# A graph layer on one core: node steps three iterations behind the edge steps instead of four, and the product of the edge shares in the iteration of its own edge step

### What is the reference?

```python
def ref(h, w, src, dst, W1, b1, W2, b2, U1, c1, U2, c2):
    msg_in = jnp.concatenate([h[src], h[dst], w[:, None]], axis=1)
    msg = jax.nn.relu(msg_in @ W1 + b1) @ W2 + b2
    agg = jax.ops.segment_max(msg, dst, num_segments=n)
    deg = jax.ops.segment_sum(jnp.ones((dst.shape[0],), jnp.int32), dst, num_segments=n)
    agg = jnp.where((deg > 0)[:, None], agg, jnp.zeros((), h.dtype))
    upd_in = jnp.concatenate([h, agg], axis=1)
    return jax.nn.relu(upd_in @ U1 + c1) @ U2 + c2

x = _layernorm(x + ref(x, edge_weight, src, dst, ...))
```

### What does the change do?

DELAY, the number of iterations by which node steps run behind edge steps, goes from 4 to 3. On TensorE the edge share of step i moves from iteration i + 1 (between the message product and the first node update) to iteration i (behind the second node product). On ScalarE the copy of its rows and their store move from iteration i + 1 (ahead of the biased maximum) to iteration i (behind the second relu and the first square root).

```diff
--- before.py
+++ after.py
@@ -21,7 +21,7 @@
     J = NB // P
     assert -(-N // NB) == STEPS
     R = 4
-    DELAY = 4
+    DELAY = 3
     CH = -(-E // (P * P))
     EP = CH * P * P
     ROWS = STEPS * EB
@@ -634,7 +634,7 @@
 
             def iteration(i, u):
                 node, node_next = at(i, u, -DELAY), at(i, u, 1 - DELAY)
-                edge_next, edge_past = at(i, u, 1), at(i, u, -1)
+                edge_next = at(i, u, 1)
                 if isinstance(i, int) and R * i + u == 1:
                     cuts()
                 if real(i, u):
@@ -644,11 +644,11 @@
                     node_hidden(*node, 0)
                 if real(i, u):
                     messages(i, u)
-                if real(*edge_past):
-                    edge_share(*edge_past)
                 if real(*node):
                     node_updates(*node, 0)
                     node_hidden(*node, 1)
+                if real(i, u):
+                    edge_share(i, u)
                 if real(*edge_next):
                     transpose_edges(*edge_next)
                 if real(*node_next):
@@ -734,15 +734,15 @@
                 if real(*node):
                     node_rows_T(*node, 1)
                     node_relu(*node, 0)
-                if real(*edge_past):
-                    if isinstance(i, int) and R * i + u == 1:
-                        act.wait_ge(tables_ok, 3)
-                    share_rows(*edge_past)
                 if real(i, u):
                     biased_max(i, u)
                 if real(*node):
                     node_relu(*node, 1)
                     root(*node, 0)
+                if real(i, u):
+                    if isinstance(i, int) and R * i + u == 0:
+                        act.wait_ge(tables_ok, 3)
+                    share_rows(i, u)
                 if real(*edge_next):
                     edge_rows_T(*edge_next)
                 if real(*node_next):
```

### Where does the old version spend its time?

The page is one execution under the profiler, slowest core; times in us unless marked ns, Lnnn a source line. Parts: engine busy times, 40 slices in busy tenths (PEclk is TensorE's granted clock), DMA queues, the critical chain, the costliest instruction groups (busy, mean ns, idle before and its releaser), DMA issues.

```text
span 1179.6 us, 27771 instructions
## 1 busy us (share of the span) xinstructions
PE 1106.2 (94%) x6733; PEld 854.8 (72%) x6832; DVE 944.7 (80%) x3311; ACT 585.8 (50%) x1276; POOL 775.8 (66%) x799
## 2 busy tenths in 40 slices
PE   2579999999999999999999999999999999999972
PEld 1457777777777777777777777777777777777762
DVE  3468888888888888888888888888888888888884
ACT  1145555555555555555555555555555555555531
POOL 6777777777776676776777776766766767764000
PEclk9899999999999999999999999999999999999997
DMA  5158787878877877777878778778778787787551
GB/s 167 47 149 220 230 225 231 235 220 232 240 214 228 238 208 231 225 219 234 219 219 237 219 222 236 213 226 233 224 220 233 214 232 221 222 234 211 167 166 57
DMA packets 266765, 248.36 MB, mean 211 GB/s; under 512 B 37163, under 2 KB 204102, under 8 KB 266735
## 3 DMA queue, kind: packets, MB, share of 16 engines
q1 hardware_dynamic: 187789, 169.39, 49.7%
q0 software_dynamic: 25088, 51.43, 15.9%
q10 hardware_dynamic: 53858, 27.21, 8.0%
HBM read 169.50 MB, written 78.41 MB: 210 GB/s over the span
## 4 chain that ended last, share of the span: by engine, by line
PE 91%; DVE 3%; DMA 1%; issue 1%; ACT 1%; SPq 1%; POOL 0%; ACTq 0%; DVEq 0%
PE pZn L631 16%; PE pHn L618 14%; PE pHn L615 14%; PE pAU L608 7%; PE pM L599 7%; PE pXdH L593 7%; PE pXdH L595 7%; PE pXn L585 7%; PE pXs L576 4%; PE pXdH L576 4%; PE pXdH L592 2%; PE pZn L629 2%; PE pZn L568 1%; DMA agw<-agu_d 1%; DMA agu_d<-agu 0%
## 5 line engine op out<-in xcount | busy, mean ns | idle before, releaser
L438 POOL DMA_INDIRECT xs<-in_x_dram,gi x392 | 376.8, 961 | 182.5 <-issue 111.6
L438 POOL DMA_INDIRECT xd<-in_x_dram,gi x392 | 391.9, 1000 | 119.6 <-issue 118.0
L618 PEld LDWEIGHTS pHn<-lm,agw 128*128 128x128 f32 x1568 | 206.8, 192 | 94.1 <-issue 94.1
L975 DVE TENSOR_SCALAR on<-on,mv,rstd 128x128 f32<-128x128 f32 x784 | 226.7, 366 | 7.1
L719 ACT ACTIVATE hn<-pHn,c1c 128x512 f32<-128x512 f32 x196 | 134.7, 687 | 167.5 <-PE pHn L618 164.1
L631 PE MATMUL pZn<-u,hn 128*128 128x128 f32 x1568 | 206.6, 275 | 8.8 <-ACT hn L719 3.9
L631 PEld LDWEIGHTS pZn<-u,hn 128*128 128x128 f32 x1568 | 206.0, 192 | 7.2
L618 PE MATMUL pHn<-lm,agw 128*128 128x128 f32 x1568 | 207.5, 275 | 0.0
L615 PE MATMUL pHn<-xnT,u1a 128*128 128x512 f32 x392 | 201.3, 595 | 0.0
L956 DVE TENSOR_TENSOR on<-pZn,xn 128x512 f32<-128x512 f32 x196 | 134.8, 688 | 72.1 <-PE pZn L631 70.7
L933 DVE TENSOR_TENSOR_SCAN agg<-mk,agg,pM 128x512 f32<-128x512 bf16 x97 | 124.1, 1280 | 74.1 <-PE pM L599 74.1
(11 more groups left out here) (102 smaller groups left out, 1085.3 us busy)
## 6 DMA issues: line engine op xcount, KB each, us to landing
agw<-agu_d SPq DMA_DIRECT2D x784, 64.5 KB
xn<-in_x_dram SPq DMA_DIRECT2D x98, 512.0 KB, 5.6
out_dram<-on SPq DMA_DIRECT2D x97, 512.0 KB
agu_d<-agu ACTq DMA_DIRECT2D x98, 258.0 KB
mk<-mask_d SPq DMA_DIRECT2D x98, 128.0 KB
xs<-in_x_dram,gi POOLq DMA_INDIRECT x392
xd<-in_x_dram,gi POOLq DMA_INDIRECT x392
w<-wpart_d SPq DMA_DIRECT2D x98, 9.0 KB
```

The costliest lines, as they stand in the source:

```text
L438: pool.indirect_dma_start(rows[:, u, j, :], None, x[:, :], bass.IndirectOffsetOnAxis(ap=gi[:, u, k, j:j + 1], axis=0)).then_inc(gathered[u ...
L618: last = nc.tensor.matmul(pHn[:, :].rearrange("p (g j q) -> p j g q", j=G, q=P // G)[:, j], agw[:, u, b * G + j, 0:D], lm[:, b * G + j, :] ...
L975: last = nc.vector.tensor_scalar(z[:, g, :], z[:, g, :], mv[:, b, g, 0:1], rstd[:, b, g:g + 1], ALU.subtract, ALU.mult)
```

### How fast was the old version?

| | |
|---|---|
| median of 3 runs | 1179.8 us (1179.67 to 1181.22) |
| the profiled execution, its own time | 1181.45 us |
| its span in the profile | 1179.6 us |
| TensorE (PE) busy | 1106.2 us, 94% of the span |
| VectorE (DVE) busy | 944.7 us, 80% |
| GpSimd (POOL) busy | 775.8 us, 66% |
| ScalarE (ACT) busy | 585.8 us, 50% |
| chain of waits that ended last | PE 91%, DVE 3% |
| HBM traffic | 210 GB/s over the span |

### What was predicted before the run?

TensorE was taken to bound the kernel where the change acts. A relu stall of 8 us in the body plus about 0 at the ends made it 8 us slower: 1187.5 us, range 1180 to 1199.

### Did it help?

Run time went up by 2.3%.

| | before | after |
|---|---|---|
| median, us | 1180.51 (1179.67 to 1181.71) | 1206.68 (1205.06 to 1212.09) |
| ratio, with its 95% interval | 1 | 1.0229 (1.0193 to 1.0265) |
| span of the profiled execution, us | 1179.6 | 1210.3 |

The kernel became 26 us slower; 1187.5 us was predicted, with a range of 1180 to 1199. The profiled execution after is the slowest of its four runs (1212.09 us), so some of what it shows is larger than in a typical run.

What follows compares the result with a forecast made beforehand.

Steps and rivals of the forecast that it cites:

- the relu would come into the open: On TensorE, with the edge share moved behind, the first node update is next at 604.41 and finds its relu unfinished until 604.44.
- Its size: Stall of the node update for its relu on TensorE: 0.08 us an iteration, over some 95 iterations 8 us.
- late windows would stay a tail risk: Edge store leaves ScalarE some 3 us later in the iteration; late windows would stall VectorE, raising the time towards 1200.
- nothing is gained at the ends: Start and end of the kernel: -8.9 + 11.15 - 3 + 1 us, about 0.
- The way to a faster kernel: Relu still in time, and the start gives back a whole 7.4 us edge-only iteration: 1174.6 us; chance of faster 0.13.

### Why was the prediction right in direction and far too small?

The main cause of the 26 us is the new place of the edge share, from behind the message product to behind the second node product. With it alone, and the node steps four iterations behind as before, the kernel took 1204.62 us, against 1206.68 for the whole change. TensorE now meets the first relu of the node step unfinished in every iteration: with that delay 93 iterations took 15.0 us longer than before. The three edge-only iterations at the start took 8.9 us longer. In the kernel with the whole change, with window loads that read other rows and wait for no store the kernel took 1197.89 us; with the bias product of the update, which doesn't read the relu's result, issued ahead of the wait for it as well, 1182.87, 15.0 us less.

The second cause is late windows, and it came with the shorter delay. Edge stores now go out 8.2 us sooner after their edge step, but the node steps that read them come 11.15 us sooner. With window loads that wait for no store the changed kernel took 1197.89 us instead of 1206.68, 8.8 us less. By these times, without that wait the shorter delay would have been a gain of 6.7 us (1204.62 to 1197.89); the late windows ate it. With the old order and the shorter delay alone, one run took 1572.39 us. With both causes removed, 1.9 us are left over the kernel before (1182.87 against 1180.97, measured beside it).

- **That the relu would come into the open: right.** The prediction read it from the profile before: the relu ran from 603.75 to 604.44, the message product was through at 604.41, and only the edge share stood between them and the update. In the changed kernel the update waits in every regular iteration, and so it does with the delay back at four, where the regular iteration is 11.32 us too.
- **Its size: missed by half.** 0.08 us an iteration was forecast, from the relu's end and 0.05 us for the release. The regular iteration grew by 0.168 (11.147 to 11.315 us): the gap between message product and update is 0.15, since the release took 0.12 us (608.29 to 608.41); the other 0.02 us are unexplained. Over 93 iterations that is 15.6 us instead of 8. With the bias product ahead of the wait the iteration is at 11.15 again.
- **That late windows would stay a tail risk: wrong, and the largest miss.** The prediction named the path, a store 3 us later in the iteration (2.9 measured) and windows behind it that could raise the time towards 1200, and gave it no term in the sum. In the profiled execution the path from one edge share to the one two iterations on takes 23.6 us where two regular iterations take 22.6, and 15 iterations lasted longer than the regular one, 10.8 us together, with 5 us more at the end; by the medians of all runs the wait for stores cost 8.8. With window loads that wait for no store one such iteration was left, the second with a node step, at 12.2 us. What was missing was the sum along the path: 5.0 us for the store to land, 1.8 to the first load, 5.1 from the first issue to the last, 5.3 until it lands, 2.1 of VectorE's list up to the running maximum, 2.1 until the edge share starts and 2.2 from there to the next store, 23.6 us together. In the trace before, a store at 606.44 is followed by its window loads at 613.22, so the long wait could be seen there; it was not added to the rest of the path, which comes to a little more than two iterations.
- **That nothing is gained at the ends: right as a sum by luck, wrong in its parts.** 0 was forecast: 8.9 us won at the end, 11.15 for the iteration that now holds both steps, and 2 won at the start. With windows that wait for no store the first four iterations, of which the last now holds both steps, took 11.7 us more (11.15 - 2 = 9.15 was forecast), and the time from the last edge step to the end was 12.2 shorter. The 8.9 us were read from a single iteration with nodes alone, which also carried the last edge share; the next took 10.9 (1131.9 to 1142.8). At the start the edge-only iterations went from 7.4 to 10.4 us, since the edge share now stands behind the running maximum and the biased maximum with no node work to fill the time.
- **The way to a faster kernel** needed a relu in time and a start that gives back an edge-only iteration. Neither happened.

The two causes don't add. The bias product ahead of the wait was worth 8.1 us where windows waited for stores and 15.0 where they didn't, because TensorE's hole had given the windows time. Taking a small stall out of a loop that is nearly closed hands its time to the next wait.

What stays open: why the release of the update took 0.12 us in the middle of the span and 0.05 us in iterations with nodes alone, and whether the 7 us between the runs of the changed kernel (1205.06 to 1212.09 us) are a different number of long iterations, as only the slowest of them has a profile.

### What carries over to other kernels?

When work moves behind something on the engine that bounds the kernel, look at what it covered where it stood: here 0.89 us of other work hid a relu, and removing the cover cost 0.17 us in each of 93 iterations though no work was added. Before a pipeline is made shallower, add up the whole path from a store to the next store that depends on it, with landings, register reads and the list of each engine on the way, and compare it with the iterations it may take; "DMA: Bandwidth & Descriptors" of the Trainium skill ("Rules for kernel authors") advises to issue a DMA early and wait for it late. The change left 2.9 us less between a store and its readers, and the 8.8 us that the wait for stores cost agree with that advice. Where a product doesn't read what is waited for, issue it before the wait: here that took the stall away whole.

### What did the runs show of the hardware that was not expected?

TensorE's clock fell at the start of the changed kernel. In an edge-only iteration TensorE stood idle for 2.13 us ahead of the edge share, and then the same eight products took 1.87 us from their start to the next work (59.42 to 61.29), where they took 0.89 before. The windows view (us; busy time and instructions of PE, PEld, DVE, ACT and POOL; granted clock, DMA share, GB/s) and the timeline after:

```profile
56.20:59.40 3.20, 1.09 (x2) 0.27 (x2) 2.00 (x6) 0.72 (x1) 2.29 (x4) 0.97 0.14 41
59.40:63.30 3.90, 3.56 (x16) 3.33 (x16) 2.94 (x19) 0.96 (x3) 2.98 (x4) 0.59 0.22 61
```

```profile
59.42 2.08 PE L608 MATMUL pAU<-u1b,aggb 128*128 128x128 f32 x8 [2.13 <-ACT aggb L710]
61.29 1.06 PE L576 MATMUL pXs<-ident,xs 128*128 128x128 f32 x4
```

The granted clock is 0.59 over this stretch, that is mostly the lower of its two levels, 1.2 instead of 2.4 GHz, and twice the time for the products fits it. So an idle stretch cost more than its own length: of the 3 us by which such an iteration grew, about 1 us is the slower edge share. "TensorE: Matmul & The Clock Gate" of the Trainium skill ("What's actually happening") names these two levels, and the trace agrees. The clock fell at the end of the kernel before, too: TensorE waits 2.13 us ahead of the update at 1136.41, the granted clock from 1138.9 to 1141.6 is 0.57, and the one-hot products of the next half take 1.70 us (1138.97 to 1140.67) instead of 0.89.
